# A four-layer graph network on one core: the last layer's groups staged deeper, and the look-up of layer 1 from a table of 256 by 196

**Profile.** How to read it: one execution, slowest core, us unless ns; L and a number is a source line. 1 busy time by engine, 2 the same in 40 slices (tenths; PEclk the granted TensorE clock), 3 DMA queues, 4 the chain that set the end, 5 groups by cost and what they waited for, 6 DMA issues and landing times. The chain is left out here.

```text
span 3032.4 us, 28690 instructions
## 1 busy us (share of the span) xinstructions
PE 1913.0 (63%) x5928; PEld 936.9 (31%) x5928; DVE 2097.5 (69%) x3788; ACT 863.4 (28%) x1464; POOL 1604.3 (53%) x2113
## 2 busy tenths in 40 slices
PE   2479999985666411366512115888884878778775
PEld 2334444432333201122211113444442333333332
DVE  6767777768999799455467885666654866667664
ACT  0000000001121222354400222333332645545553
POOL 1077777746555460677522214555544666666664
PEclk9889999996777655677755557999996998998897
DMA  2124444332211111111133001222213332333330
GB/s 60 32 79 125 128 128 124 112 101 50 51 45 47 24 52 58 30 25 24 19 103 120 19 21 45 60 61 60 58 48 84 106 85 84 95 92 86 96 94 30
DMA packets 128962, 209.19 MB, mean 69 GB/s; under 512 B 39007, under 2 KB 60390, under 8 KB 128071
## 3 DMA queue, kind: packets, MB, share of 16 engines
q1 hardware_dynamic: 86560, 170.73, 18.5%
q0 software_dynamic: 38400, 37.35, 6.4%
q10 hardware_dynamic: 3958, 0.63, 0.1%
HBM read 170.27 MB, written 66.66 MB: 78 GB/s over the span
## 5 line engine op out<-in xcount | busy, mean ns | idle before, releaser
L1124 POOL DMA_INDIRECT G<-ta,ST x400 | 399.2, 998 | 309.9 <-issue 111.9
L1129 PE MATMUL ps<-ident,H 128*128 128x128 f32 x500 | 125.4, 398 | 500.4 <-DVE H L894 500.4
L1013 PE MATMUL ps<-big,W0S 128*128 128x512 f32 x800 | 354.3, 596 | 7.5 <-DVE big L1053 7.5
L878 ACT ACTIVATE SQ<-XC 128x512 f32<-128x512 f32 x200 | 125.9, 630 | 667.6 <-DVE XC L873 640.7
L2074 POOL DMA_INDIRECT out_dram<-XG,SCT x200 | 249.2, 1246 | 113.4 <-issue 58.1
L1124 POOL DMA_INDIRECT G<-tb,ST x200 | 194.1, 970 | 188.1 <-issue 146.0
L951 POOL DMA_INDIRECT G<-in_x_dram,ST x200 | 191.4, 957 | 157.9 <-ACT ST L918 97.9
L1129 PEld LDWEIGHTS ps<-ident,H 128*128 128x128 f32 x500 | 80.5, 198 | 577.6 <-DVE H L894 575.1
L959 POOL DMA_INDIRECT XG<-in_x_dram,ST x200 | 192.4, 962 | 62.8 <-issue 62.8
L1013 PEld LDWEIGHTS ps<-big,W0S 128*128 128x128 f32 x800 | 149.5, 192 | 177.9 <-issue 169.9
L868 DVE TENSOR_TENSOR Y<-G,CB 128x512 f32<-128x512 f32 x50 | 34.8, 696 | 240.9 <-DMA G<-tb,ST 129.5
(11 more groups left out here) (446 smaller groups left out, 4673.7 us busy)
## 6 DMA issues: line engine op xcount, KB each, us to landing
ta<-XD SPq DMA_DIRECT2D x50, 256.0 KB
W0S<-ew_d SPq DMA_DIRECT2D x25, 512.0 KB
TY<-rcnt_d SPq DMA_DIRECT2D x25, 512.0 KB, 3.8
ta<-in_x_dram SPq DMA_DIRECT2D x25, 500.0 KB
tb<-in_x_dram SPq DMA_DIRECT2D x25, 500.0 KB
G<-in_x_dram SPq DMA_DIRECT2D x50, 250.0 KB
out_dram<-XG SPq DMA_DIRECT2D x50, 250.0 KB
FL<-same_prev_d SPq DMA_DIRECT2D x150, 64.0 KB, 2.5
```

The source lines that it names most:

```text
L878: nc.scalar.activation(SQ[k][:], XC[k][:], ACT.Square).then_inc(sem(name + " squares"), 1)
L1013: ins = nc.tensor.matmul(PS[2 + 2 * h + m][:], W0S[:, g, 2 * m:2 * m + 2, :].rearrange("p l o -> p (l o)"), MASKED[h][g], start=(g == 0), ...
L1124: nc.gpsimd.indirect_dma_start(G[k][:, c, :], None, table, bass.IndirectOffsetOnAxis(ap=ST[k][:, 0, c:c + 1], axis=0)).then_inc(sem(f"{nam ...
L1129: ins = nc.tensor.transpose(out[:, j * P:(j + 1) * P], hrow(k, j), ident[:])
```

**Timings so far.**

| what | value |
|---|---|
| median of 3 runs | 3031.69 us (3029.32 to 3034.53) |
| the profiled execution | 3034.06 us, span 3032.4 us |
| busy over the span | TensorE 63%, VectorE 69%, ScalarE 28%, GpSimd 53% |
| mean granted clock of TensorE | 0.811 of full speed |
| POOL writes of the result, L2074 | 200, 249.2 us busy, 1246 ns each |
| POOL gathers, L1124 from `tb` | 200, 194.1 us busy, 970 ns each |
| VectorE picks, L1255 | 200, 112.5 us busy, 620 ns each |

**Task.**

```python
def _L1_gnn_ref(x, edge_index, W, gamma, beta):
    agg = jax.ops.segment_sum(x[src], dst, num_segments=n)
    mean_agg = agg / jnp.maximum(cnt, 1.0)[:, None]
    h = jax.nn.elu(mean_agg @ W)          # then a norm over the nodes
def _L3_gnn_ref(...):
    m = x @ W
    h = jnp.concatenate([ew * m[dst], ew * m[src], ew * (edge_attr[:, :3] @ We + be)], -1) @ Wpre + bpre
    # per destination: mean, min, max, std of h over its edges
    agg = jnp.concatenate([mean, mn, mx, std], axis=-1)
    o2 = agg * (logd / avg_log); o3 = o2 * (avg_log / logd)
    out = jnp.concatenate([m, agg, o2, o3], axis=-1) @ Wpost + bpost
    gi = out @ Wih + bih; gh = x @ Whh + bhh
    r = sigmoid(ir + hr); z = sigmoid(iz + hz); n = tanh(i_n + r * h_n)
    return (1.0 - z) * n + z * x
h = jnp.maximum(_layernorm(x, axis=-1), 0.0)
x = x + _L3_gnn_ref(h, ...)
```

**Patch.** In L1 the lane is now the low 8 bits of the source number, given by two one-hots of 128 lanes, and a look-up is 4 matmuls of 196 columns (was 2 of 392), summed in one bank, so that the pick reads 196 columns (was 392). In the last layer the own rows of a group are loaded again from `tb` and `XD` becomes room for second buffers (means, maxima, gathered rows); the gathers run 5 groups ahead, the norm 4, the turn 3, the messages 2. GpSimd writes group i-1 in round i and waits for the writes of two rounds before, not for its own; the way back of i-1 (transposes, sum with the own rows) lies in round i and has a PSUM bank shared with the turn; the copies of the own half of `ENDS` go from VectorE to a DMA; ScalarE's table for the gates is loaded ahead by hand. Cut to its core:

```diff
-                nc.vector.tensor_scalar(r_sli[:], r_src[:], 127, None, ALU.bitwise_and).then_inc(f, 1)
+                nc.vector.tensor_scalar(r_sli[:], r_src[:], 255, None, ALU.bitwise_and).then_inc(f, 1)
...
-                    pe.wait_ge(sem("l1 hot"), i + 1)
+                    pe.wait_ge(sem("l1 hot"), 2 * i + 2)
                     for c in columns:
                         if not (isinstance(i, int) and i == 0 and c < 4):
                             pe.wait_ge(sem("l1 picked"), 8 * i + c - 3)
                         at = (c % 2) * 512 + (c // 2) * P
-                        for n in range(2):
-                            ins = nc.tensor.matmul(PS[LOOK[c % 4]][:, 0:2 * HIN], TY[k][:, 1, at:at + P], WHERE[:, n, :],
-                                                   start=(n == 0), stop=(n == 1))
+                        for a in range(2):
+                            for n in range(2):
+                                ins = nc.tensor.matmul(PS[LOOK[c % 4]][:, 0:HIN], HOT[k][:, a, at:at + P], WHERE[:, n, a * HIN:(a + 1) * HIN],
+                                                       start=(a + n == 0), stop=(a + n == 2))
...
-                    nc.vector.tensor_scalar(TY[k][:, 1, :], TY[k][:, 0, :], col(C_LANE), None, ALU.is_equal).then_inc(sem("l1 hot"), 1)
+                    for a in range(2):
+                        nc.vector.tensor_scalar(HOT[k][:, a, :], TY[k][:, 0, :], col((C_LANE, C_LANE2)[a]), None, ALU.is_equal).then_inc(sem("l1 hot"), 1)
...
-                        nc.vector.scalar_tensor_tensor(out=picked[c % 4], in0=GROUPS, scalar=key[:, c:c + 1], in1=PS[LOOK[c % 4]][:, 0:2 * HIN],
+                        nc.vector.scalar_tensor_tensor(out=picked[c % 4], in0=GROUPS, scalar=key[:, c:c + 1], in1=PS[LOOK[c % 4]][:, 0:HIN],
...
-        ENDS = [HS, sb("ENDS1", [P, 512])]
+        MM = [XD[:, k * 1024:(k + 1) * 1024] for k in range(2)]
+        S2 = [XD[:, (2 + k) * 1024:(3 + k) * 1024] for k in range(2)]
+        G3 = [rows(XD[:, 4096 + k * 512:4608 + k * 512]) for k in range(2)]
+        XR = [XD[:, 5120 + k * 512:5632 + k * 512] for k in range(2)]
+        ENDS = [XD[:, 6144 + h * 512:6656 + h * 512] for h in range(2)]
...
-                pool.sem_inc(sem("l3 rows free"), 2)
-                for i in range(3):
-                    gather(pool, i, i % 2, "l3", tb)
-                def body(i, r, k):
-                    if exists(i + 3):
-                        gather(pool, i + 3, 1 - k, "l3", tb)
+                def gather_rows(i, k):
+                    pool.wait_ge(sem("l3 staged"), i + 1)
+                    pool.sem_inc(sem("l3 turn"), 1)
+                    for c in range(8):
+                        nc.gpsimd.indirect_dma_start(G3[k][:, c, :], None, tb, bass.IndirectOffsetOnAxis(ap=ST[k][:, 0, c:c + 1], axis=0)).then_inc(sem(f"l3 landed {k}"), 16)
+                def write_rows(i, n, k):
+                    if not (isinstance(i, int) and i < 2):
+                        pool.wait_ge(sem(f"l3 written {k}"), 128 * n)
+                        pool.sem_inc(sem("l3 out turn"), 1)
...
-                    pool.wait_ge(sem(f"l3 written {k}"), 128 * r + 128)
-                    pool.sem_inc(sem("l3 rows free"), 1)
-                rounds(pool, body)
+                for i in range(5):
+                    gather_rows(i, i % 2)
+                def body(i, r, k):
+                    if exists(i + 5):
+                        gather_rows(i + 5, 1 - k)
+                    if began(i - 1):
+                        write_rows(i - 1, r - 1 + k, 1 - k)
+                rounds(pool, body, first=2, peel=2, tail=4)
+                write_rows(NPAIR - 1, NPAIR // 2, 0)
+                for k in range(2):
+                    pool.wait_ge(sem(f"l3 written {k}"), 128 * (NPAIR // 2 + 1 - k))
...
+                        sp.dma_start(ENDS[h][D:P, :], HH[h * D:(h + 1) * D, bass.ds(i * 512, 512)]).then_inc(sem("l3 hd landed"), 16)
...
+                def load_own(i, k):
+                    sp.dma_start(XR[k], edge_rows(tb, i)).then_inc(sem(f"l3 own landed {k}"), 16)
...
                 def body(i, r, k):
-                    if exists(i + 3):
-                        gather_stage(act, i + 3, 1 - k, "l3")
                     if exists(i + 1):
-                        operands(i + 1)
-                    if exists(i + 2):
-                        ln_square(act, k, "l3", i + 2)
+                        mean_squared(i + 1, 1 - k)
                     act.wait_ge(sem("l3 total"), i + 1)
                     nc.scalar.activation(OT, PS[3][:], ACT.Identity, bias=col(C_POST)).then_inc(sem("l3 out"), 1)
+                    if exists(i + 1):
+                        std(i + 1, 1 - k)
+                    nc.scalar.preload_act_table_set("sigmoid_and_others")
                     act.wait_ge(sem("l3 gate r"), i + 1)
                     nc.scalar.activation(ZR[:, 512:1024], PS[5][:], ACT.Sigmoid, bias=col(C_R)).then_inc(sem("l3 sr"), 1)
-                    if exists(i + 1):
-                        mean_squared(i + 1)
                     act.wait_ge(sem("l3 gate z"), i + 1)
                     nc.scalar.activation(ZR[:, 0:512], PS[4][:], ACT.Sigmoid, bias=col(C_Z)).then_inc(sem("l3 sz"), 1)
                     act.wait_ge(sem("l3 n sum"), i + 1)
                     nc.scalar.activation(NT, RH[:], ACT.Tanh, bias=col(C_IN)).then_inc(sem("l3 n"), 1)
-                    if exists(i + 1):
-                        load_log_exp(act)
+                    load_log_exp(act)
+                    if exists(i + 4):
+                        normalise(i + 4, k)
+                    if exists(i + 6):
+                        gather_stage(act, i + 6, k, "l3")
                     if exists(i + 2):
-                        ln_rstd(act, k, "l3", i + 2)
-                    if exists(i + 1):
-                        std(i + 1)
-                    if exists(i + 2):
-                        source(i + 2)
-                rounds(act, body)
+                        operands(i + 2)
+                    if exists(i + 3):
+                        source(i + 3)
+                rounds(act, body, tail=4)
...
+                def back(i):
+                    pe.wait_ge(sem("l3 f"), i + 1)
+                    if exists(i + 3):
+                        pe.wait_ge(sem("l3 hs"), 2 * i + 8)
+                    for j in range(4):
+                        ins = nc.tensor.transpose(PS[0][:, j * P:(j + 1) * P], FF[:, j * P:(j + 1) * P], ident[:])
+                    ins.then_inc(sem("l3 back"), 1)
...
                 def body(i, r, k):
                     pe.wait_ge(sem("l3 std"), i + 1)
+                    if began(i - 1):
+                        pe.wait_ge(sem("l3 n sum"), i)
                     for h, c in enumerate(both):
-                        nc.tensor.matmul(PS[6 + h][:], bd["mq"][:], MM[:, c], start=True, stop=False)
-                        nc.tensor.matmul(PS[6 + h][:], bd["xq"][:], S2[:, c], start=False, stop=True).then_inc(sem("l3 q"), 1)
-                    if exists(i + 1):
-                        raw_ends(i + 1)
+                        nc.tensor.matmul(PS[6 + h][:], bd["mq"][:], MM[k][:, c], start=True, stop=False)
+                        nc.tensor.matmul(PS[6 + h][:], bd["xq"][:], S2[k][:, c], start=False, stop=True).then_inc(sem("l3 q"), 1)
+                    nc.tensor.matmul(PS[3][:], bd["u0"][:], own(i), start=True, stop=False)
                     for h, c in enumerate(both):
-                        nc.tensor.matmul(PS[3][:], bd[("mmA", "mmB")[h]][:], MM[:, c], start=False, stop=False)
-                        ins = nc.tensor.matmul(PS[3][:], bd[("xxA", "xxB")[h]][:], S2[:, c], start=False, stop=False)
+                        nc.tensor.matmul(PS[3][:], bd[("mmA", "mmB")[h]][:], MM[k][:, c], start=False, stop=False)
+                        ins = nc.tensor.matmul(PS[3][:], bd[("xxA", "xxB")[h]][:], S2[k][:, c], start=False, stop=False)
                     ins.then_inc(sem("l3 aggregates used"), 1)
+                    if began(i - 1):
+                        back(i - 1)
                     for h, c in enumerate(both):
                         pe.wait_ge(sem("l3 scaled"), 2 * i + h + 1)
                         ins = nc.tensor.matmul(PS[3][:], bd[("sumA", "sumB")[h]][:], ZZ[:, c], start=False, stop=(h == 1))
                     ins.then_inc(sem("l3 total"), 1)
-                    nc.tensor.matmul(PS[6][:], bd["hn"][:], dst(i), start=True, stop=True)
+                    if began(i - 1):
+                        pe.wait_ge(sem("l3 sz"), i)
+                    nc.tensor.matmul(PS[5][:], bd["hr"][:], own(i), start=True, stop=False)
+                    nc.tensor.matmul(PS[4][:], bd["hz"][:], own(i), start=True, stop=False)
+                    nc.tensor.matmul(PS[6][:], bd["hn"][:], own(i), start=True, stop=True)
                     pe.wait_ge(sem("l3 out"), i + 1)
                     nc.tensor.matmul(PS[5][:], bd["r"][:], OT, start=False, stop=True).then_inc(sem("l3 gate r"), 1)
```

(126 more changed lines are left out.)

123 lines of the change are left out of this document (64 added, 59 removed).

**Outcome.** New time over old: 0.9715, so faster.

The changed kernel takes 2941.9 us (2938.2 to 2946.9) against 3033.1 us of the kernel before on the same chip: ratio 0.9715, 95% interval 0.9693 to 0.9737. Its profiled execution has a span of 2942.2 us.

A forecast was written before the change was run, and what follows sets the result against it. The prediction took GpSimd to bound the last layer: 115 us from the landing wait, less 24 us filling and 10 us at the end, leaves 80 us; with 10 us from the look-up, 3032 - 80 - 10 = 2942 us, range 2900 to 2990 us.

The forecast's parts named there:

- The step that set the direction: Last layer: GpSimd sets the 28.8 us round, idling 4.61 us for its own writes; the other engines have slack.
- The round: Last layer: taking the landing wait off GpSimd's loop cuts a round from 28.8 to 24.2 us, 115 us over 25 groups.
- Filling and draining: Last layer: deeper pipeline costs one more round of filling (24 us); last five rounds, without gathers, cost some 2 us each (10 us).
- The look-up: L1: shorter picks less the second one-hot save at most 28 us over 25 groups; 10 us counted, as picks outrun matmuls.

**Why the prediction was right in its total and wrong in its terms.**

**The cause.** In the last layer GpSimd issued eight gathers and eight writes a group and then stood idle until its own writes had landed: 92.1 us ahead of the gathers of 20 rounds, 4.6 us each. The rest of its steady round was issues and the fixed gaps between them. The change waits for the writes of two rounds before, and this wait is gone. Moving that one wait by two rounds in the old kernel, with nothing else of the diff, took 2951.5 us against 3027 us of the kernel before (ratio 0.9756, interval 0.9740 to 0.9772); the full change has the ratio 0.9715 (0.9693 to 0.9737). So the moved wait alone gives 76 us of the 86, about nine tenths. The rest of the diff adds little to it, and not in the steady rounds: against the old kernel with the wait moved, the profiled changed kernel loses 18 us in its first 18 rounds and 16 us in filling, and wins 37 us at the end.

**The step that set the direction held.** The prediction took GpSimd for the engine that bounds the last layer, though its busy share was 53% of the span and 64% of the stage, below VectorE and TensorE, because its timeline had no idle time but the landing wait and the fixed gaps (0.30 us between issues, 0.95 us once a round). After the change only the gaps are left in a steady round: 19.6 us of issues and some 5.7 us of gaps make the round of 25.4 us. With one of VectorE's scans replaced by a plain maximum of half the length, GpSimd's issues took 0.7 us a round less and the round 0.8 us less (25.4 to 24.6). VectorE's own work got 1.1 us shorter too, so this run alone does not tell the two apart; the sum of issues and gaps does.

**The round was mis-sized.** Predicted were 28.8 - 4.6 = 24.2 us and 115 us over 25 groups, with GpSimd's issues as long as before. The round came out at 25.4 us (28.5 before, means over fifteen rounds), 3.1 us less. Three reasons:
- GpSimd's issues got longer, 443.3 to 474.7 us for the 400 of them, 17.9 to 19.6 us a round. An issue that begins in the midst of a VectorE instruction with two SBUF operands ends only 0.75 to 0.9 us after it. With VectorE's program in another order more issues begin so: of the 16 a round, 2.4 took over 1.2 us in the kernel before and 4.5 in the changed one. In the old order with the wait moved it was 3.0, and the round was 24.4 us, close to the 24.2.
- The profile shows the wait in 23 rounds, not 25 of 4.61 us: 92.1 us ahead of gathers, and 6.1 us in three rounds of the end.
- Of each wait 0.30 us stays as the fixed gap.

**Filling and draining were mis-sized, in the other direction.** The prediction charged 24 us for a deeper fill and 10 us for the end. From the first gather to the first write it takes 87.5 us (was 71.9), 15.6 us more. The end got shorter too: from the first write of the 19th group to that of the 25th it takes 98.1 us (2822.34 to 2920.44 us), was 144.8 us (2866.23 to 3011.01). Five groups of gathers are issued ahead, so GpSimd has only writes left there and sends two groups of them 11.1 and 14.2 us apart, before the chain through TensorE, ScalarE and VectorE (some 20.5 us a round) holds it up for 9 us each time. Together the measured terms are -52 us in the first 18 rounds, -47 us behind them and +16 us of filling, which makes -83 us. The forecast, cut at the same place, was -83 us (18 times 4.6), -22 us (7 times 4.6, less the 10) and +24 us, -81 us. So the rounds brought 31 us less than forecast, the end 25 us more and the filling cost 8 us less: the near agreement of the totals is luck.

**The look-up was mis-sized.** Forecast were 10 us; put into the old kernel alone it gives the ratio 0.9993 (0.9982 to 1.0004), about 2 us. The prediction saw that the shorter picks would outrun the look-up's matmuls, and still let 10 us stand of the 28 us that it had worked out as the most (8 shorter picks less a second one-hot, 25 times); that step failed. VectorE was 92% busy there and TensorE 65%, but TensorE does the second half of a group's look-ups behind work that waits for VectorE's scans, and the fifth pick waits for it. Its look-ups have as many columns as before, so the 41 us that the picks saved came back as 28 us more of waits for TensorE (7.8 to 35.7 us) and some 12 us of second one-hots, with the picks' stretch at 320.8 and 320.7 us. With half of the look-up's matmuls left out of the changed kernel the stretch fell to 291.1 us and the kernel to 2908.2 us (one run).

**Why the deep pipeline alone would have helped too.** With the landing wait put back into the changed kernel it took 2971.7 us (ratio 0.9817), 31 us over the change and not the 70 us or more that 4.6 us a round would make. That is 55 us under the kernel before, so the two gains overlap: the moved wait alone gives 76 us, the new order with the wait kept 55 us, both 86 us. The wait is 2.2 to 2.5 us in 14 of 17 rounds there. In the old order SyncE issued three loads of 512, 256 and 256 KB beside a group's last writes, the last load in most rounds 1.1 us before the last write's issue ended; in the new one they are some 12 us ahead. With the old order and those loads cut to one partition the wait fell from 4.6 to 2.3 us a round, and the kernel to 2997.0 us (ratio 0.9882). So about half of the landing wait came from what shared the DMA engines, which the prediction did not ask.

**What stays open.** Of the 90 us between the profiled executions, some 83 lie in the last layer; the other 7 arise from 1050 us to its first gather, in stages that the diff doesn't touch. They are probably no part of the gain: the old kernel with only its landing wait moved, and the one with only the thin loads, are unchanged up to there and reached the first gather at 2280.5 and 2277.9 us (2286.7 in the kernel before, 2279.2 in the changed one), so executions differ there by as much.

**What to carry to other kernels.**

Look for the engine whose timeline has no gap but one: its busy share need not be the highest (here 64%, with TensorE at 77%), since the fixed gap between its instructions and a wait for its own transfers do not count as busy. Move that one wait (to the transfer of two rounds before, where the buffers are double already) before anything is restructured; here a few lines gave nine tenths of the gain. When an operation of a nearly full engine is made shorter, check what stands ahead of its operands in the program of the engine that feeds it: a feeder that is 65% busy can still hand over too late, and the gain turns into a wait.

**What the runs showed of the hardware.**

An indirect DMA of GpSimd takes 0.94 to 1.03 us to issue when VectorE idles, and is delayed when it begins in the midst of a VectorE instruction with two operands in SBUF. In the changed kernel, from its trace (end of VectorE's instruction against end of the issue):

```profile
2614.50 2.35 DVE L2318 TENSOR_TENSOR_SCAN big<-TY,CR,big 128x1024 f32<-128x1024 bf16 x1 [0.71 <-ACT big L2171]
2616.77 1.26 DVE L2369 TENSOR_TENSOR BEFORE<-ps,big 128x512 f32<-128x512 f32 x2
2617.95 2.34 DVE L2326 TENSOR_TENSOR_SCAN XD<-big,CR 128x1024 f32<-128x1024 bf16 x1
```

The gather issued at 2614.92 us takes 2.69 us and ends 0.76 us after the first scan; the one issued at 2619.16 us takes 1.88 us and ends 0.75 us after the second. The gather issued at 2617.91 us, just ahead of the second scan, takes 0.94 us. The scan is not held up by it: in the last layer of this trace it took 2.34 us in the median both where an issue was under way at its start and where none was. Over the rounds from 2340 to 2880 us, issues that began under the products and sums that read PSUM (L2369, L2312) took 0.95 and 0.96 us in the mean, those under a reduction 0.97 us, those under the differences and products of two SBUF tiles up to 2.02 us, and those under the first scan 2.55 us in the mean. The page "SBUF — State Buffer" of the Trainium skill, section "Who interferes with whom", says that an instruction of VectorE with two SBUF inputs contends with a GpSimd instruction that reads SBUF, and that the order of issue decides who blocks. The trace agrees in so far as an issue that begins just ahead of the scan is not delayed and one that begins 0.4 us into it is (2.69 us); it does not show that GpSimd ever holds up VectorE. The same section infers that `tensor_tensor` does not hold up the generation of descriptors; here the measurement decides otherwise: with the maxima's scan replaced by a plain maximum, an issue that began 0.12 us into a 64x1024 difference of two SBUF tiles took 1.95 us.

The issue's record ends long before the transfer: a group's last write was issued by 2708.79 us in the kernel before, and the next gather, which waits for the landing, began 4.61 us later. The Trainium skill's page "Perfetto Trace Analysis", section "DMA Instruction — SWDGE (GPSIMD)", says that the profiler ends such an instruction with its descriptors and not with the data; this trace agrees. The wait for the landing was 4.6 us with 1 MB of other loads issued beside it and 2.2 to 2.5 us without.
